# Transposes between the first steps, POOL's wide work held behind DVE's short steps, a new layout of the latent values, and operand copies moved to the sync queue

### Which function is being tuned?

```python
xn = _layernorm(x)                      # x: 8 x 512 x 256
# latent attention: 16 heads of 16; per token, over its 16 heads
q = xn @ Wq + bq
k, v = split((xn @ Wdown + bdown) @ Wup + bup)
q, k = apply_rope(q), apply_rope(k)
att = softmax(einsum('bthd,btgd->bthg', q, k) / sqrt(16))
s = einsum('bthg,btgd->bthd', att, v).reshape(B, T, D) @ Wout + bout
# second branch: attention over tokens, plus 8 experts, top 2 by gate
attn = softmax(einsum('bqhd,bkhd->bhqk', q2, k2) / sqrt(16)) @ v2
gate = softmax(xn @ W_gate + b_gate); top_g, top_i = top_k(gate, 2)
moe = sum over the two experts of top_g * (xn @ W_experts[e] + b_experts[e])
out = x + s * silu(attn + moe)
```

### Which lines change?

- `warm`: 30 transposes of the identity in one step become 22 + 6 + 6 + 6 + 6; the first two steps stand ahead of the x transposes, two more between the second and third group of x transposes, the last behind the first latent scores.
- `BEHIND`: POOL's clearing of `strip` waits for DVE's three `sh` steps; its bias product and its splits of weight pieces 7 to 9 wait for `gc3`, the last gate step of DVE.
- `v_dram` and `v_rel` have the four token tiles innermost: runs of 64 floats in the reload instead of 16; DVE writes the values with that stride, and the values' product reads its weights with it.
- `stB` moves from POOL's queue to the sync queue, behind `row.1` and `mkd`; `onesf` and `xag` now stand ahead of `row.2`; the lists of all engines are in new orders, those of PE, ACT and DVE throughout (cut below to their beginnings).

```diff
-WARM = (30,)
+WARM = (22, 6, 6, 6, 6)
 PE_ORDER = """
-warm.0@0 tr.0@0 tr.1@1 tr.2@2 vg.1@3 vg.0@0 vg.3@2 vg.2@3 xs.1@45 qk.0@2 lat@3 xs.0@45 qk.1@0 sel.0.0@2
+warm.0@0 warm.1@0 tr.0@1 tr.1@0 warm.2@2 warm.3@1 tr.2@2 vg.0@1 vg.1@0 xs.0@45 qk.1@2 xs.1@67 qk.0@3 vg.3@4 vg.2@5 lat@2
...
 POOL_ORDER = """
-k_ident k_hot k_far k_vone k_half k_iota rs.0 k_ones k_swap rs.1 k_vones k_cone rs.2 k_strip k_onecol k_pick wl.6 k_bias wl.9 wl.7 wl.8 rwk ad.0.1
-stB.1.1 stB.0.1 ad.0.2 rwq stB.0.0 k_sums ad.0.3 ae.0 stB.1.0 ad.1.1 vrl ad.1.2 ad.1.3 ae.1 hb.0 hb.1 xa.0 hb.2 xa.1 xa.2 hb.3.0 xa.3.0 hb.3.1 xa.3.1
+k_ident k_half k_hot k_ones k_cone k_swap rs.0 rs.1 rs.2 k_iota k_vone k_onecol k_far k_vones k_strip k_pick k_bias wl.6 wl.7 wl.8 wl.9 ad.0.1 rwq
+k_sums ad.0.2 ad.0.3 rwk ae.0 ad.1.1 vrl ad.1.2 ad.1.3 ae.1 hb.0 xa.0 hb.1 hb.2 xa.1 xa.2 hb.3.1 xa.3.1 hb.3.0 xa.3.0
 SP_ORDER = """
-x.0 x.1 x.2 ld.2 ld.3 ld.0 ld.1 ld.6 ld.5 ld.4 ld.9 ld.8 rowb ld.7 stA.0.1 stA.1.1 stA.1.0 ebl vst stA.0.0 mkd row.0 mqd row.1 row.2 onesf xag wol
-lrow row.3 row.4 smv onv out.1 out.0 out.2 out.3
+x.0 x.1 x.2 ld.2 ld.0 ld.1 ld.5 ebl ld.4 ld.3 ld.8 ld.6 rowb stA.1.1 stA.0.0 ld.7 stA.0.1 stA.1.0 ld.9 stB.0.1 row.0 vst mqd row.1 mkd stB.0.0 stB.1.1
+stB.1.0 onesf xag row.2 lrow row.3 wol row.4 smv onv out.2 out.3 out.1 out.0
+BEHIND = {('k_strip',): [('sh', 0), ('sh', 1), ('sh', 2)], ('k_bias',): [('gc3',)], ('wl', 7): [('gc3',)], ('wl', 8): [('gc3',)], ('wl', 9): [('gc3',)]}
-        v_dram = nc.dram_tensor("v_dram", [T, D], F32, kind="Internal").ap()
+        v_dram = nc.dram_tensor("v_dram", [P, H, DH, TILES], F32, kind="Internal").ap()
-        v_rel = sb("v_rel", [P, T // GT, DH + 1])
+        v_rel = sb("v_rel", [P, GQ, DH + 1, TILES])
-        v_sb = attn = x_in
+        attn = x_in
+        v_sb = x_in.rearrange("p t d -> p (t d)").rearrange("p (n d q) -> p n d q", n=H, q=TILES)
...
-                queue.dma_start(v_dram.rearrange("(t p) d -> p t d", p=P), v_sb[:]).then_inc(D_["v_stored"], 16)
+                queue.dma_start(v_dram, v_sb[:]).then_inc(D_["v_stored"], 16)
...
-                    queue.dma_start(v_rel[k::GT, :, 0:DH], v_dram.rearrange("(g t) (n d) -> t n g d", t=GT, d=DH)[k]).then_inc(D_["v_loaded"], 16)
+                    queue.dma_start(v_rel[k::GT, :, 0:DH, :], v_dram.rearrange("(g t) n d q -> t n g d q", t=GT)[k]).then_inc(D_["v_loaded"], 16)
...
-                            last = pe.matmul(psum[...], v_rel[:, GQ * q + 4 * s + n, :],
+                            last = pe.matmul(psum[...], v_rel[:, 4 * s + n, :, q],
...
-                    last = dve.tensor_tensor(v_sb[:, 2 * k:2 * k + 2, :], by_tile(bank("mv", k)),
+                    last = dve.tensor_tensor(v_sb.rearrange("p n d q -> p q (n d)")[:, 2 * k:2 * k + 2], by_tile(bank("mv", k)),
...
             def step(name, *i):
+                for other in BEHIND.get((name, *i), ()):
+                    on.wait_ge(*done(*other))
```

More of the change, by code:

```diff
@@ L89 @@
 PE_ORDER = """
[L90 to L97, removed]
@@ L98 @@
-at.0@5 S.6.1@23 T.4.0@01 T.5.2@67 T.5.1@23 S.6.0@01 pv.1.0@4 T.4.1@67 T.5.3@01 S.6.3@23 mpv.3@5 S.7.0@67 T.2.2@23 T.5.0@01 pv.1.1@4 mxT.4@5 mst.2@0167
-pv.1.2@4 pv.2.0@5 T.4.2@01 T.4.3@23 mpv.2@6 pv.2.1@5 T.6.2@23 T.7.0@01 T.6.0@67 pv.1.3@4 pv.2.2@5 T.6.1@01 T.7.1@67 at.1@4 pv.2.3@5 pv.3.0@23 T.7.3@01
-T.7.2@67 T.6.3@45 pv.3.1@23 at.2@6 pv.3.2@23 on@0145 pv.3.3@23 at.3.0@4 at.3.1@5 wo.0@0 wo.1@4 wo.2@5 wo.3@0
+warm.0@0 warm.1@0 tr.0@1 tr.1@0 warm.2@2 warm.3@1 tr.2@2 vg.0@1 vg.1@0 xs.0@45 qk.1@2 xs.1@67 qk.0@3 vg.3@4 vg.2@5 lat@2 sel.1.1@6 qk.2@7 sel.0.0@3
@@ new lines @@
+sel.1.0@2 mv.0@6 mq.1@3 sel.0.1@6 S.0.0@01 S.0.1@45 S.0.3@23 qk.3@7 mk.1@6 mv.1@0 mk.0@1 S.0.2@23 gT@6 mq.0@1 mxT.0@0 eb@2345 S.1.2@67 moe.2.0.0@01
+S.1.3@45 moe.3.0.0@23 moe.2.0.1@01 S.3.2@67 moe.3.0.1@23 S.1.0@45 moe.2.0.2@01 S.1.1@67 moe.3.0.2@23 moe.2.0.3@01 moe.0.0.0@45 mxT.1@6 moe.3.0.3@23
+moe.0.0.1@45 T.0.1@67 moe.0.0.2@45 moe.0.1.0@10 S.3.1@67 moe.0.0.3@45 S.2.0@23 moe.0.1.1@10 S.3.0@67 moe.0.1.2@10 T.1.0@23 moe.0.1.3@10 S.2.1@45
+moe.3.1.0@67 S.2.3@23 moe.3.1.1@67 T.1.2@45 S.3.3@01 moe.3.1.2@67 T.1.1@23 moe.1.0.0@45 moe.3.1.3@67 moe.1.0.1@45 T.0.3@23 moe.1.0.2@45 S.2.2@01
@@ new lines @@
+moe.1.0.3@45 ms.0@2367 warm.4@4 T.0.0@01 ms.2@2345 ms.1@0167 pv.0.0@4 T.0.2@23 mxT.2@5 pv.0.1@4 ms.3@2367 T.1.3@01 pv.0.2@4 moe.1.1.0@56 S.4.1@01
+moe.1.1.1@56 S.4.3@23 moe.1.1.2@56 S.4.0@01 moe.1.1.3@56 S.5.3@23 pv.0.3@4 mmT@5 T.3.3@01 S.5.2@67 T.2.1@23 S.5.1@45 T.3.2@01 S.6.2@67 moe.2.1.0@23
+T.3.0@45 S.6.3@01 moe.2.1.1@23 T.2.3@67 S.4.2@45 moe.2.1.2@23 S.5.0@01 T.3.1@67 moe.2.1.3@23 T.2.0@45 mst.1@0167 mxT.3@2 S.7.2@45 at.0@3 T.2.2@67
+pv.1.0@2 mst.0@0145 S.7.3@67 mpv.1@3 S.7.1@01 T.4.2@67 pv.1.1@2 T.5.2@45 T.4.3@01 S.6.1@67 mpv.0@3 T.5.3@45 S.6.0@67 T.4.0@01 pv.1.2@2 S.7.0@45
@@ L101 @@
+T.4.1@67 T.5.0@01 pv.1.3@2 mxT.4@3 mst.3@4567 mst.2@0123 pv.2.0@4 T.5.1@67 mpv.3@5 mpv.2@2 pv.2.1@4 T.6.1@67 T.7.1@23 T.6.0@01 pv.2.2@4 T.7.0@67
+at.1@5 pv.2.3@4 pv.3.0@67 T.6.2@23 T.6.3@45 T.7.2@01 pv.3.1@67 at.2@2 T.7.3@01 pv.3.2@67 on@2345 pv.3.3@67 at.3.1@2 at.3.0@3 wo.2@4 wo.3@2 wo.0@3
+wo.1@4
 """
 ACT_ORDER = """
-k_rq k_rk xn.0 xn.1 wh.2 xn.2 xn.3 xh.1 xh.0 wh.3 xh.2 wh.1 v.1 v.0 v.3 wh.6 v.2 xe.1 wh.5 qh.0 ge wh.4 lh xe.0 qh.1 se.0.1 se.0.0 qh.2 wh.9 mke.1
-se.1.0 se.1.1 wh.7 qh.3 mke.0 wh.8 mqe.0 mqe.1 gc ebc.0 ebc.1 sc.0.0 sc.0.1 sc.0.2 sc.0.3 ex.0.2@0 ex.0.0@1 ex.1.2@2 ex.1.0@3 sc.1.0 sc.1.1 ex.0.1@4
@@ L105 @@
-ex.1.1@5 ex.1.3@1 ex.0.3@3 ex.3.0@4 av.0 ex.3.1@5 ex.3.2@0 ex.2.1@2 ex.2.3@1 sc.1.2 sc.1.3 ex.2.0@3 mex.1.0 mex.1.1 mex.0.0 oe.1 mex.0.1 mex.3.0
-mex.3.1 oe.0 ex.3.3@6 ex.4.0@7 ex.5.2@8 ex.5.1@9 ex.4.1@10 ex.5.3@11 oe.3 ex.5.0@12 ex.2.2@13 mex.2.0 tn.0 mex.2.1 ex.4.2@3 ex.4.3@4 oe.2 ex.7.0@2
-ex.6.0@5 av.1 ex.6.2@0 ex.6.1@13 ex.7.1@7 av.2 tn.1 ex.7.2@12 ex.6.3@9 ex.7.3@10 tn.2 av.3.0 av.3.1 tn.3.0 tn.3.1
+k_rq xn.0 xn.1 xh.0 wh.2 xn.3 xn.2 xh.1 xh.2 v.0 wh.1 wh.5 v.1 xe.0 qh.1 wh.4 wh.3 xe.1 qh.0 v.2 v.3 lh se.1.1 ge wh.6 se.0.0 qh.2 se.1.0 mqe.1 se.0.1
@@ new lines @@
+k_rk mke.1 mke.0 qh.3 wh.7 gc mqe.0 ebc.1 ebc.0 wh.8 wh.9 ex.0.1@0 sc.0.0 sc.0.1 ex.1.0@1 sc.0.2 sc.0.3 ex.1.2@2 ex.1.1@3 ex.0.3@4 sc.1.0 sc.1.1
+ex.0.0@5 ex.0.2@1 ex.1.3@5 sc.1.2 sc.1.3 av.0 ex.3.3@0 ex.2.1@3 ex.3.2@1 ex.3.0@2 ex.2.3@4 ex.3.1@5 ex.2.0@6 mex.1.1 mex.1.0 ex.2.2@7 tn.0 mex.0.0
+mex.0.1 ex.4.2@8 oe.1 ex.5.2@9 ex.4.3@10 ex.5.3@11 ex.4.0@12 oe.0 ex.4.1@13 av.1 ex.5.0@2 mex.3.0 mex.3.1 mex.2.1 mex.2.0 ex.5.1@6 oe.3 oe.2 ex.6.1@3
+ex.6.0@5 ex.7.0@1 ex.7.1@7 av.2 tn.1 ex.6.2@0 ex.7.2@4 ex.6.3@2 ex.7.3@12 tn.2 av.3.1 av.3.0 tn.3.1 tn.3.0
@@ L108 @@
 """
 DVE_ORDER = """
[L110 to L113, removed]
@@ L114 @@
-wz.2 onm.1 onm.0 am.3.0 za.3.0 am.3.1 wz.3.0 za.3.1 wm.0 wz.3.1 wm.1 wm.2 fa.1 fa.0 wm.3 fa.2 fa.3
+st.0 st.1 sh.0 sh.1 st.2 xl.0 sh.2 wl.2 wh.0 xl.1 wl.0 xl.2 wl.3 ql.1 wl.4 wl.1 wl.5 lg.2 lg.3 lg.1 lg.0 ga ql.0 ll gc1 gc2 mve.0 ql.2 gc3 mx.0.0
+mx.0.3 mx.0.1 mve.1 mx.0.2 ql.3 m1.0 m2.0 mx.1.2 mx.1.3 mx.3.2 mx.1.0 mx.1.1 md.2.0 m1.1 m2.1 md.2.1 md.3.0 md.3.1 mx.3.1 mx.2.0 mx.3.0 mx.2.1 mx.2.3
+mx.3.3 md.3.2 md.3.3 mx.2.2 mmx.0.0 mmx.0.1 mmx.2.1 mmx.2.0 mmx.1.1 m1.2 m2.2 mmx.1.0 mmx.3.1 mmx.3.0 mx.4.1 mx.4.3 mx.4.0 mx.5.3 mmc mx.5.2 mx.5.1
@@ L115 @@
+mx.6.2 mx.6.3 mx.4.2 mx.5.0 md.2.2 md.2.3 m1.3 m2.3 mx.7.2 am.0 za.0 mx.7.3 wz.0 mx.7.1 mx.6.1 mx.6.0 mx.7.0 m1.4 m2.4 am.1 za.1 wz.1 rec am.2 za.2
+wz.2 onm.0 onm.1 am.3.1 za.3.1 am.3.0 wz.3.1 za.3.0 wm.2 wz.3.0 wm.3 wm.0 fa.2 fa.3 wm.1 fa.1 fa.0
 """
 POOL_ORDER = """
-k_ident k_hot k_far k_vone k_half k_iota rs.0 k_ones k_swap rs.1 k_vones k_cone rs.2 k_strip k_onecol k_pick wl.6 k_bias wl.9 wl.7 wl.8 rwk ad.0.1
-stB.1.1 stB.0.1 ad.0.2 rwq stB.0.0 k_sums ad.0.3 ae.0 stB.1.0 ad.1.1 vrl ad.1.2 ad.1.3 ae.1 hb.0 hb.1 xa.0 hb.2 xa.1 xa.2 hb.3.0 xa.3.0 hb.3.1 xa.3.1
+k_ident k_half k_hot k_ones k_cone k_swap rs.0 rs.1 rs.2 k_iota k_vone k_onecol k_far k_vones k_strip k_pick k_bias wl.6 wl.7 wl.8 wl.9 ad.0.1 rwq
@@ L671, in step @@
                         for q in range(4):
-                            last = pe.matmul(psum[32 * q:32 * q + DH + 1, BANKS[name, s][0], P * n:P * n + P], v_rel[:, GQ * q + 4 * s + n, :],
+                            last = pe.matmul(psum[32 * q:32 * q + DH + 1, BANKS[name, s][0], P * n:P * n + P], v_rel[:, 4 * s + n, :, q],
                                              mp[:, s % 2, q, P * n:P * n + P], start=True, stop=True)
@@ L1085, in step @@
                 if name == "k_vones":
-                    last = pool.memset(v_rel[:, :, DH:DH + 1], 1.0)
+                    last = pool.memset(v_rel[:, :, DH, :], 1.0)
                 if name == "rs":
```

### What did one profiled run look like?

One profiled execution on the slowest core, in us unless ns is written; L12 is line 12 of the kernel. 1 busy time (PEld: TensorE's weight loads), 2 busy tenths in 40 slices (PEclk: granted clock), 3 DMA queues, 4 the chain that ended last, 5 costly groups with the idle time before them and its releaser, 6 DMA issues.

```text
span 131.2 us, 2700 instructions; the slowest of 8 cores (121.5 to 131.2 us)
## 1 busy us (share of the span) xinstructions
PE 114.3 (87%) x1062; PEld 75.5 (58%) x1062; DVE 87.9 (67%) x155; ACT 78.2 (60%) x112; POOL 57.9 (44%) x92
## 2 busy tenths in 40 slices
PE   5956999977999999997986299999989999999880
PEld 5935988854657877575642047667742544345560
DVE  0277358899887999968999218896386621054792
ACT  5959299890722044658205055856996889898210
POOL 5669688087242309999993000083000002004660
PEclk9995599999999999999999855999995999999999
DMA  2999941234591591763887981000000000047004
GB/s 60 196 292 317 275 188 31 53 83 136 178 116 17 90 72 42 123 127 67 135 24 83 155 140 28 0 0 6 9 0 0 0 6 4 10 58 107 3 0 160
DMA packets 8800, 11.12 MB, mean 85 GB/s; under 512 B 1316, under 2 KB 6228, under 8 KB 8788
## 3 DMA queue, kind: packets, MB, share of 16 engines
q1 hardware_dynamic: 7956, 8.86, 31.1%
q0 software_dynamic: 832, 2.10, 11.1%
HBM read 5.79 MB, written 1.05 MB: 52 GB/s over the span
## 4 chain that ended last, share of the span: by engine, by line
PE 56%; DMA 14%; DVE 12%; ACT 6%; SPq 4%; issue 4%; POOL 1%; DVEq 0%
PE psum L599 12%; PE psum L617 11%; PE psum L520 10%; PE psum L636 8%; DMA fk<-ones 7%; PE psum L657 4%; DMA x_in<-in_x 4%; DVE negmax L965 4%; DMA fq<-mparts 3%; SPq L476 3%; DVE z L1018 3%; PE psum L672 2%; PE psum L686 2%; PE psum L622 2%; ACT mp L847 2%
## 5 line engine op out<-in xcount | busy, mean ns | idle before, releaser
L965 DVE TENSOR_REDUCE negmax<-psum 128x2 f32<-128x1024 f32 x32 | 38.1, 1221 | 13.1 <-PE psum L599 13.1
L823 ACT ACTIVATE probs<-psum 128x1024 f32<-128x1024 f32 x32 | 31.7, 1029 | 18.5 <-PE psum L599 18.3
L599 PE MATMUL psum<-fq,fk 50*128 50x512 f32 x64 | 14.8, 497 | 5.1 <-DMA fk<-ones 3.4
L617 PE MATMUL psum<-probs,v_one 128*17 128x512 f32 (+1 forms) x160 | 17.9, 555 | 0.1
L755 POOL TENSOR_TENSOR s_half<-th,rowb 128x256 f32<-128x256 f32 (+1 forms) x5 | 3.1, 622 | 31.2 <-DVE th L1031 31.2
L599 PE MATMUL psum<-fk,fq 48*128 48x512 f32 x64 | 14.7, 461 | 1.6 <-DVE x_in L959 1.5
L599 PEld LDWEIGHTS psum<-fq,fk 50*128 50x128 f32 x64 | 6.3, 202 | 14.6 <-ACT probs L823 4.8
L1128 POOL TENSOR_TENSOR w_lo<-w_raw,w_hi 128x1024 fp32r<-128x1024 f32 x4 | 10.1, 2518 | 7.6 <-ACT w_hi L782 7.6
L1156 POOL TENSOR_TENSOR acc<-acc,su 128x512 f32<-128x512 f32 x4 | 5.2, 1288 | 15.5 <-ACT su L834 15.4
L834 ACT ACTIVATE su<-psum,combine 128x256 f32<-128x256 f32 x16 | 6.3, 475 | 9.5 <-PE psum L636 9.4
L599 PEld LDWEIGHTS psum<-fk,fq 48*128 48x128 f32 x64 | 6.6, 200 | 7.2 <-issue 2.4
(11 more groups left out here) (144 smaller groups left out, 240.0 us busy)
## 6 DMA issues: line engine op xcount, KB each, us to landing
w_raw<-in_w SPq DMA_DIRECT2D x4, 512.0 KB, 10.4
w_raw<-in_w SPq DMA_DIRECT2D x4, 256.0 KB, 7.4
fk<-parts POOLq DMA_DIRECT2D x6, 128.0 KB, 3.7
fq<-parts POOLq DMA_DIRECT2D x6, 128.0 KB, 4.2
v_dram<-x_in SPq DMA_DIRECT2D x1, 512.0 KB, 3.2
rk<-mraw SPq DMA_DIRECT2D x4, 128.0 KB, 4.9
rq<-mraw SPq DMA_DIRECT2D x4, 128.0 KB, 4.8
v_rel<-v_dram POOLq DMA_DIRECT2D x8, 64.0 KB, 9.0
```

The costliest lines, as they stand in the source:

```text
L599: last = pe.matmul(slot(name, *i)[:, y, :], a[64 * y:64 * y + rows, j, P * tile:P * tile + P], b[64 * y:64 * y + rows, j, :], start=True, ...
L617: last = pe.matmul(psum[32 * h:32 * h + DH + 1, b, n], v_one[:, kt, 4 * g + h, :], unit[:, h % 2, n], start=(kt == 0), stop=(kt == TILES - 1))
L823: last = act.activation(probs[n][:], slot("T", j, kt), ACT.Exp, scale=SCALE)
L965: last = dve.tensor_reduce(negmax[:, first + q:first + q + each + 1:each], slot("S", j, q), AX, ALU.max, negate=True)
```

### How fast was the old version?

| what | value |
| --- | --- |
| time, three runs | 133.6 us median (132.6, 133.6, 143.97) |
| time of the profiled execution | 133.34 us |
| its span, slowest core (core 5) | 131.2 us |
| spans of cores 0 to 7 | 123.1, 125.8, 128.6, 121.5, 122.8, 131.2, 125.4, 130.0 us |
| busy on core 5: PE, DVE, ACT, POOL | 87%, 67%, 60%, 44% |
| chain that ended last: PE, DMA, DVE, ACT | 56%, 14%, 12%, 6% |
| PE idle before matmuls of L599 (scores T) | 5.1 us, of it 3.4 us for the ones rows of `fk` |
| PE idle before matmuls of L599 (scores S) | 1.6 us, of it 1.5 us for DVE's latent values |
| granted TensorE clock, slices of 3.28 us | half speed from about 9.8 to 16.4 us and for some 6.5 us after 75 us |
| `v_rel` loads | 8 of 64 KB, 9.0 us from issue to landing |

### What was expected?

The prediction took the kernel to be bound by TensorE and by what holds its operands back. Its terms, 1.5 + 2 + 5 = 8.5 us of 133.6, were cut to 8 for another slowest core: 125.5 us, range 121 to 131.

### Faster or slower?

The kernel now needs 8.1% less time.

The kernel after takes 122.8 us (median of four, 122.05 to 124.75), the kernel before 133.66 us: a ratio of 0.919, with a 95% interval of 0.909 to 0.930. That is 10.8 us less. Some executions of a kernel are longer than its others, most of them with a die at a lower clock (124.75 us here, 143.97 us for the kernel before), and the ratios, and from here on the times, leave them out: 122.05 to 123.33 us, median 122.3, for the kernel after.

What follows compares the result with a forecast made beforehand.

Steps and rivals of the forecast that it cites:

- The term for the stretched steps: DVE's shift and sum of picks, stretched by POOL's wide work; holding that work behind them was to gain 2 us.
- The term for the early clock: TensorE at half clock from about 9.8 to 16.4 us; warming between the x transposes was to gain 1.5 us.
- The term for the ones rows: Late ones rows of fk, amid v_rel's 64-byte pieces, stall and slow TensorE; earlier issue and 256-byte pieces gain 5 us.
- The way to the other side: Sync queue's key marks and twelve copies delay latent scores and third maxima some 8 us: 137 us; over 2% slower 0.04.

### Why the forecast of 125.5 us held, and which of its terms did not

**The main cause of the gain**, as far as the runs rank the parts, is that short operations of DVE are no longer stretched by POOL's wide ones, and that TensorE, which had waited for DVE behind them, no longer falls to half clock. With the waits that hold POOL's wide work back as the only edit, the kernel before came down from 132.8 to 127.2 us (ratio 0.965, 0.948 to 0.981). With those waits alone taken out of the kernel after, the time rose from 122.3 to 125.0 us (to the kernel before the ratio is 0.944, 0.935 to 0.953, against 0.919, 0.909 to 0.930, with them): the largest step of the three things that were taken out. (Put in alone, the ones rows sooner or the new layout gave nearly as much, some 4 us each; taken out of the kernel after, both together cost 0.7 us, which is not clear of the noise.) The same run shows the cause inside it. On seven cores the gate's product took 1.8 us and ended with POOL's split of 128x1024, TensorE waited 1.9 us, and the cores ended at 121.2 to 125.4 us; six of the seven then ran below full clock, one did not. On the eighth the split began 0.75 us after the product had ended, the product took 0.19 us, and the core ended at 117.7 us. Not all of the gain is this: a step nearly as large, 2.4 us, came with the new lists of steps and what was changed along with them (below).

The Trainium skill, SBUF — State Buffer, section SBUF: two separate sides, says that DVE and GpSimd share a pair of ports, which one holds for its whole instruction while the other is blocked, and that this can happen to DVE operations with two SBUF inputs beside a GpSimd operation that reads SBUF, and to those in a mode that uses two ports. The trace agrees in part. The shift, the sum of picks and the gate's product have two SBUF inputs, and the last two end within 0.05 us of POOL's split (on core 5, 28.90 against 28.85 us for the sum of picks in the kernel before, 23.42 against 23.37 us for the product). A cast with one input was stretched too, from 0.16 to 1.86 us, and ended 0.03 us behind the split; whether it ran in such a mode no run here shows. The shift is an exception to "whole instruction": on core 5 of the kernel before it ended at 10.13 us, and POOL's clearing of `strip`, which began 0.06 us before it, ran on to 11.87 us. It took 1.00 us with that clearing beside it and 0.16 us once the clearing was held back.

**The term for the stretched steps was mis-sized.** The prediction gave them 2 us of 8.5, from 1.5 us of idle time of TensorE on core 5. As the only edit the waits gave 3.5%, which is 4.7 us of 132.8. Three things were left out. First, other operations were stretched: the gate's product took 0.5 to 1.9 us on the eight cores of the kernel before, and the cast of the expert numbers 1.9 us on cores 2, 6 and 7, where it lay beneath a split, and 0.16 us on the others. Secondly, those three cores waited 3.3 us for the latent values and not 1.5; the time is that of whichever core is slowest. Thirdly, behind such a wait the clock can fall: it was 0.83, 0.83 and 0.66 from 30 to 40 us on those three cores, and 1.00 on all eight once the steps were short. The prediction priced the clock behind the wait for the ones rows, but not behind this one.

**The term for the early clock was right in mechanism and wrong as a gain of its own.** It was put at 1.5 us. Cores 2, 6 and 7 of the kernel before had the full clock there already, and ended at 128.6, 125.4 and 130.0 us, not ahead of the others (121.5 to 131.2). Twelve transposes more between the x transposes, as the only edit to the kernel before, kept the clock at 1.00 from 8 to 17 us on every core, and the kernel was not faster but slower (134.7 against 132.8 us, ratio 1.026, 1.002 to 1.051). DVE's gate steps came sooner (on core 3 the product at 17.75 us instead of 19.87), and on every core the product and the cast fell beneath POOL's splits and took 1.9 us each. TensorE waited 3.26 us for DVE instead of 1.5 on core 3, and ran at 0.67 from 30 to 40 us where it had kept 1.00. In the whole change, where DVE is in time, going back to 30 transposes took 123.6 us: 1.3 us more, ranges just overlapping, with cores that lost the early clock some 2.7 us behind those that did not. So the term pays only behind the other one.

**The term for the ones rows was right for the old order of work only, and one of its reasons was incomplete.** The prediction counted 5 us, since the ones rows landed 9.14 us after their issue and TensorE stood 3.4 us and then ran at 0.84. Issuing them and the reload of x sooner as the only edit gave a ratio of 0.968 (0.940 to 0.995), the new layout as the only edit 0.970 (0.943 to 0.997): some 4 us each, with wide intervals. Each removes the wait on every core, so the second has no wait left to remove, and they can't add up. And the 64-byte pieces were not the whole reason. With the reload of x out of their way, v_rel's loads landed in 5.3 us with 64-byte pieces, against 9.4 on the same core before. With the kernel after as the base, undoing both cost 0.7 us, which is not clear of the noise (123.0 against 122.3 us, the longest wait 0.9 us), since its new lists leave room there.

**The sum was near because its errors had both signs, and that is luck.** 1.5 + 2 + 5 = 8.5 us was forecast, less 0.5 for another slowest core; 10.8 were measured, inside the range. The parts that the three terms stand for, put in together with the old lists of steps, took 124.67 us (ratio 0.940), 8.2 us less than the kernel before in that series. So two terms that were too large, one that was too small and the overlap of all came out at the sum. The remaining 2.4 us to 122.3 come with the new lists of steps, with the late pairs' operands on the sync queue and with the transposes in their new places. The prediction had no term for the first two. The fastest core went from 120.0 to 116.9 us with them. Which of them gave it was not separated and stays open.

**The way to the other side did not come.** The prediction feared that the key marks and twelve copies in series on the sync queue would hold back the third maxima by 8 us. Two of the twelve stand ahead of the first maxima, and ten behind the key marks. On core 4 the third maxima were issued at 60.69 us, at once after they were ready (60.66 us), and the queue had been free since 52.8 us.

### What carries over to other kernels?

A stall of the engine that sets the end can have two prices, the wait and a half clock behind it, and the time of an eight-core program takes them from whichever core has them worst; so read waits and clock on every core, not on the slowest alone. Speeding up one engine ahead of a meeting point gains nothing until the engine that it meets is in time too, and it moves that engine's steps: here they slid beneath another engine's wide work, and the meeting came later. Don't add the terms for two edits that remove the same wait; and ask of a POOL operation of 2 us which short DVE operation can start beneath it, on every core and not in one trace alone.

### What did the runs show of the hardware?

- The clock fell after the wait of 3.3 us, when the engine was busy again. One microsecond windows of core 7 of the kernel before, 29 to 32 us:

```profile
29.00:30.00 1.00, 0.00 (x0) 0.00 (x0) 0.97 (x3) 0.00 (x0) 0.00 (x0) 1.00 0.30 100
30.00:31.00 1.00, 0.52 (x2) 0.29 (x2) 1.00 (x3) 0.00 (x0) 0.00 (x0) 0.53 0.00 0
31.00:32.00 1.00, 1.00 (x5) 0.49 (x4) 1.00 (x2) 0.00 (x0) 0.00 (x0) 0.50 0.00 0
```

  TensorE is idle at a granted clock of 1.00 (2.4 GHz), and does its next work at 0.50 (1.2 GHz). The Trainium skill, TensorE: Matmul & The Clock Gate, section HAM oscillation — how this bites in real kernels, describes the same: a wait between bursts of matmuls, and the next burst starts cold.
- A half clock can also stand behind a shorter wait. Core 4 of the kernel after waited 1.27 us until 62.04 us and was granted 0.52 and 0.50 from 64 to 67 us, although PE is shown busy from 62.04 us on. That the wait caused it is not shown: the same wait left core 1 at 1.00, and why is open.
- Small and large transfers in flight together: v_rel's eight loads in 64-byte pieces took a median of 9.4 us to land with the 512 KB reload of x among them and 5.3 us without it (core 1), and 5.4 us in 256-byte pieces with it among them (core 0).
- The strided write of the latent values (inner step of four floats) took DVE 1.96 us for the pair of 128x512, against 1.28 us with adjacent floats.
